# Gated cross attention with a mixture of experts: the value bias added by VectorE, half of the softmax exponentials head by head on ScalarE, and TensorE's loop unrolled by eight

## What was changed

The matmul with a row of ones and the bias is gone from the values; VectorE adds the bias while it takes them from PSUM into vp, and ScalarE applies the Relu in place. The second eight heads are no longer subtracted: ScalarE exponentiates each of them straight from PSUM with the negated maximum as its bias, in eight instructions; the scale 1/sqrt(8) moves into the query weights. The copy of hsT moves from VectorE to ScalarE, the maximum of the first eight heads to the end of VectorE's previous iteration, ahead of hs. In TensorE's order the routing matmuls come after the cross scores, and its loop body holds eight iterations; on GpSimd the masked remainder of k (kx_lo) stands between the two scatters. The diff, without the declarations and the code after the last batch:

```diff
@@ -106,8 +106,7 @@
         bq = sb("bq", [128, DC])
         bq16 = sb("bq16", [128, DC])
         bk = sb("bk", [128, DC])
-        bv_r = sb("bv_r", [128, D], F32R)
-        one_r = sb("one_r", [128, KP + 1], F32R)
+        bv = sb("bv", [128, D])
         maskT = sb("maskT", [KP, KC, S])
         fq = sb("fq", [128, DC, LAT])
         fk = sb("fk", [128, DC, LAT])
...
@@ -412,16 +408,16 @@
         EARLY = 6
         SETUP = 9
 
-        def pipeline(eng, iteration):
+        def pipeline(eng, iteration, step=2):
 
             def live(i):
                 return lambda lag: 0 <= i - lag < B
             lo, hi = LAST + 2, B - 2
             for i in range(-1, lo):
                 iteration(i, i % 2, live(i))
-            with eng.Fori(lo, hi - 1, 2) as i:
-                iteration(i, 0, lambda lag: True)
-                iteration(i + 1, 1, lambda lag: True)
+            with eng.Fori(lo, hi - step + 1, step) as i:
+                for k in range(step):
+                    iteration(i + k, k % 2, lambda lag: True)
             for i in range(hi, B):
                 iteration(i, i % 2, live(i))
 
...
@@ -608,7 +604,7 @@
                     context_keys(0, wk_hi, ctx_hi, start=True)
                     context_keys(0, wk_lo, ctx_hi)
                     context_keys(0, wk_hi, ctx_lo, stop=True).then_inc(s_kpa, 1)
-                    pe.wait_ge(s_vp_b, pos(i))
+                    pe.wait_ge(s_vb, pos(i))
                     if live(3):
                         pe.wait_ge(s_ao, b(3) + 1)
                     context_keys(1, wk_hi, ctx_hi, start=True)
...
@@ -634,15 +630,10 @@
                 def value(c, d):
 
                     o = pa[0:KP, c // 2, (c % 2) * D:(c % 2 + 1) * D]
-                    if d == 0:
-                        mm(o, one_r[:, 0:KP], bv_r[:], start=True, stop=False)
-                    mm(o, ctx_hi[:, u(0), d, c * KP:(c + 1) * KP], wv_hi[:, d, :], start=False, stop=False)
+                    mm(o, ctx_hi[:, u(0), d, c * KP:(c + 1) * KP], wv_hi[:, d, :], start=d == 0, stop=False)
                     mm(o, ctx_hi[:, u(0), d, c * KP:(c + 1) * KP], wv_lo[:, d, :], start=False, stop=False)
                     return mm(o, ctx_lo[:, u(0), d, c * KP:(c + 1) * KP], wv_hi[:, d, :], start=False, stop=d == DC - 1)
 
-                if static and i == 0:
-
-                    pe.wait_ge(s_bv, 4)
                 if live(0):
                     pe.wait_ge(s_kpT0, i + 1)
                     for c in range(2):
...
@@ -670,19 +661,6 @@
                 if live(2):
                     pe.wait_ge(s_exp0, b(2) + 1)
                     keys_on_partitions(0).then_inc(s_T0, 1)
-                if live(3) or live(4):
-                    pe.wait_ge(s_vp_b, i + 1)
-                if live(4):
-
-                    pe.wait_ge(s_route, route(b(4), R_OH))
-                    mm(pa[:, 1, P_EXP:P_EXP + E], tri[:, :], oh[:, u(4), :], start=True, stop=True)
-                    last = mm(pa[:, 1, P_EXP + E:P_EXP + 2 * E], one[:, :], oh[:, u(4), :], start=True, stop=True)
-                if live(3):
-
-                    pe.wait_ge(s_aoT_sb, b(3) + 1)
-                    last = mm(pa[0:S, 1, P_RT:P_RT + E], aoT[:, u(3), :], rwf[:, :], start=True, stop=True)
-                if live(3) or live(4):
-                    last.then_inc(s_rt, 1)
                 if static and i == 1:
 
                     pe.wait_ge(s_fold, 2)
...
@@ -702,6 +680,19 @@
                             last = mm(pm[1][0:KP, c * S:(c + 1) * S], kpT[:, u(0), d, c * KP:(c + 1) * KP],
                                       qpT[:, u(0), d, :], start=d == 0, stop=d == DC - 1)
                     last.then_inc(s_sc, 1)
+                if live(3) or live(4):
+                    pe.wait_ge(s_vb, i + 1)
+                if live(4):
+
+                    pe.wait_ge(s_route, route(b(4), R_OH))
+                    mm(pa[:, 1, P_EXP:P_EXP + E], tri[:, :], oh[:, u(4), :], start=True, stop=True)
+                    last = mm(pa[:, 1, P_EXP + E:P_EXP + 2 * E], one[:, :], oh[:, u(4), :], start=True, stop=True)
+                if live(3):
+
+                    pe.wait_ge(s_aoT_sb, b(3) + 1)
+                    last = mm(pa[0:S, 1, P_RT:P_RT + E], aoT[:, u(3), :], rwf[:, :], start=True, stop=True)
+                if live(3) or live(4):
+                    last.then_inc(s_rt, 1)
                 if live(1):
 
                     pe.wait_ge(s_hsT_sb, b(1) + 1)
...
@@ -719,7 +710,7 @@
 
                     pe.wait_ge(s_xn, i + 2)
                     if live(0):
-                        pe.wait_ge(s_vp_a, i + 1)
+                        pe.wait_ge(s_va, i + 1)
                     for d in range(DC):
                         last = nc.tensor.transpose(pa[:, 0, d * S:(d + 1) * S], xn[:, u(-1), d * 128:(d + 1) * 128],
                                                    ident[0:S, 0:S])
...
@@ -770,7 +761,7 @@
                     for c in range(2):
                         last = nc.tensor.transpose(pa[0:S, 1, c * 128:(c + 1) * 128], avT[:, c * S:(c + 1) * S], ident)
                     last.then_inc(s_avq, 1)
-            pipeline(pe, iteration)
+            pipeline(pe, iteration, 8)
 
             W, X, Y, Z = B - 4, B - 3, B - 2, B - 1
 
...
@@ -1001,17 +992,15 @@
                     a(kpT[:, u(0), 0, :], pa[:, 0, 0:S2], ACT.Relu, bias=bk[:, 0:1]).then_inc(s_kpT0, 1)
                     act.wait_ge(s_kpb, i + 1)
                     a(kpT[:, u(0), 1, :], pa[:, 1, 0:S2], ACT.Relu, bias=bk[:, 1:2]).then_inc(s_kpT, 1)
+                if live(2):
+                    act.wait_ge(s_sub0, b(2) + 1)
+                    a(probs[:, 0:8, :], probs[:, 0:8, :], ACT.Exp).then_inc(s_exp0, 1)
                 if live(3):
                     act.wait_ge(s_aoT, b(3) + 1)
                     a(aoT[:, u(3), :], pm[1][:, 0:S], ACT.Copy).then_inc(s_aoT_sb, 1)
-                if live(2):
-                    act.wait_ge(s_sub0, b(2) + 1)
-                    a(probs[:, 0:8, :], probs[:, 0:8, :], ACT.Exp, scale=float(KPH) ** -0.5).then_inc(s_exp0, 1)
-                if live(0):
-                    act.wait_ge(s_vpa, i + 1)
-                    a(vp[:, u(0), 0:2, :].rearrange("p c n -> p (c n)"), pa[0:KP, 0, :], ACT.Relu).then_inc(s_vp_a, 1)
-                    act.wait_ge(s_vpb, i + 1)
-                    a(vp[:, u(0), 2, :], pa[0:KP, 1, 0:D], ACT.Relu).then_inc(s_vp_b, 1)
+                if live(1):
+                    act.wait_ge(s_hsT, b(1) + 1)
+                    a(hsT[:, u(1), :, :].rearrange("p c s -> p (c s)"), pm[0][:, 0:DC * S], ACT.Copy).then_inc(s_hsT_sb, 1)
 
                 def query(n):
 
...
@@ -1027,22 +1016,31 @@
                     act.wait_ge(s_w, 16 * N_REST)
                     query(0)
                 if live(2):
-                    act.wait_ge(s_sub1, b(2) + 1)
-                    a(probs[:, 8:16, :], probs[:, 8:16, :], ACT.Exp, scale=float(KPH) ** -0.5).then_inc(s_exp1, 1)
+                    act.wait_ge(s_max, 2 * b(2) + 2)
+                    act.wait_ge(s_T1, pos(b(2)))
+                    for h in range(8, H):
+                        last = a(probs[:, h, :], sc4[0:S, h // SH, (h % SH) * S:(h % SH + 1) * S], ACT.Exp,
+                                 bias=mx[:, u(2), h:h + 1])
+                    last.then_inc(s_exp1, 1)
                     act.wait_ge(s_T0, b(2) + 1)
                     act.wait_ge(s_av, pos(b(2)))
                     a(pT[:, 0:8, :].rearrange("p (g j) s -> p g (j s)", g=2), sc4[0:S, 0:2, 0:SH * S], ACT.Copy)\
                         .then_inc(s_pT0, 1)
-                if live(3):
-                    act.wait_ge(s_route, route(b(3), R_NMX))
-                    a(pe_[:, u(3), :], lg[:, u(3), :], ACT.Exp, bias=nmx[:, u(3), :], scale=1.0,
-                      accum_out=zs[:, u(3), :]).then_inc(s_pe, 1)
+                if live(0):
+                    act.wait_ge(s_va, i + 1)
+                    a(vp[:, u(0), 0:2, :], vp[:, u(0), 0:2, :], ACT.Relu).then_inc(s_vp_a, 1)
+                    act.wait_ge(s_vb, i + 1)
+                    a(vp[:, u(0), 2, :], vp[:, u(0), 2, :], ACT.Relu).then_inc(s_vp_b, 1)
                 if live(-1):
                     act.wait_ge(s_nmr, i + 2)
                     if not (static and i < 0):
                         act.wait_ge(s_xnT, i + 1)
                     a(xn[:, u(-1), :], xs[:, u(-1), :], ACT.Identity, bias=nmr[:, u(-1), :], scale=rstd[:, u(-1), :])\
                         .then_inc(s_xn, 1)
+                if live(3):
+                    act.wait_ge(s_route, route(b(3), R_NMX))
+                    a(pe_[:, u(3), :], lg[:, u(3), :], ACT.Exp, bias=nmx[:, u(3), :], scale=1.0,
+                      accum_out=zs[:, u(3), :]).then_inc(s_pe, 1)
                 if live(1):
                     act.wait_ge(s_qkv, b(1) + 1)
                     act.wait_ge(s_s, pos(b(1)))
...
@@ -1073,13 +1071,12 @@
             pipeline(act, iteration)
 
             X, Y, Z = B - 3, B - 2, B - 1
-            scale = float(KPH) ** -0.5
 
```

(110 more changed lines are left out.)

## What the kernel has to compute

```python
qp = relu(layernorm(x) @ Wq + bq)
kp = relu(ctx @ Wk + bk)
vp = relu(ctx @ Wv + bv)                       # 375 x 256 per batch, bias along the features
logits = relu(qp @ kp.T) / sqrt(256) + mask
x = x + tanh(g_xattn) * relu(logits @ vp)

hs = layernorm(x)                              # second half
Q, K, V = hs @ q_w + q_b, hs @ k_w + k_b, hs @ v_w + v_b     # 16 heads, 8 of each used
attn = softmax(Q @ K.T / sqrt(8))              # 112 x 112 for each of 16 heads
ao = attn @ V
mla_out = concat(ao, 0) @ o_w + o_b
probs = softmax(mla_out @ router_w + router_b) # 8 experts
top 2 experts per token, weights normalised
h = gelu(mla_out @ w1[e] + b1[e]) @ w2[e] + b2[e]
x = x + tanh(g_ffn) * (hs + 0.3 * sum of the two weighted h)
```

## Baseline

| | |
|---|---|
| time, median of 3 runs | 714.05 us (712.86 to 714.17) |
| the profiled execution | 714.42 us, span 712.6 us |
| TensorE matmul (PE) busy | 651.0 us, 91% |
| TensorE weight load (PEld) busy | 583.5 us, 82% |
| VectorE (DVE) busy | 483.4 us, 68% |
| ScalarE (ACT) busy | 411.4 us, 58% |
| GpSimd (POOL) busy | 379.3 us, 53% |
| chain that ended last, by engine | PE 89%, DMA 5%, issue 2%, ACT 1%, DVE 1% |

### Its profile

How to read it: one execution, slowest core, us unless ns; L and a number is a source line. 1 busy time by engine, 2 the same in 40 slices (tenths; PEclk the granted TensorE clock), 3 DMA queues, 4 the chain that set the end, 5 groups by cost and what they waited for, 6 DMA issues and landing times.

```text
span 712.6 us, 20127 instructions
## 1 busy us (share of the span) xinstructions
PE 651.0 (91%) x5705; PEld 583.5 (82%) x5706; DVE 483.4 (68%) x1621; ACT 411.4 (58%) x1029; POOL 379.3 (53%) x583
## 2 busy tenths in 40 slices
PE   1999999999999999999999999979799999999920
PEld 1899998899899989998998899844699999999820
DVE  4257888888888888888888888795243433333356
ACT  1367777777777777777777777634244444343300
POOL 2355767766676667676767676653133333333320
PEclk9999999999999999999999999999899999999975
DMA  6255611211121111111111110043544444444589
GB/s 189 97 197 176 241 37 43 63 35 38 38 63 35 38 42 58 35 41 44 53 35 41 46 51 14 15 91 58 171 162 160 163 158 166 154 157 158 183 239 330
DMA packets 57797, 73.25 MB, mean 103 GB/s; under 512 B 7845, under 2 KB 40483, under 8 KB 57635
## 3 DMA queue, kind: packets, MB, share of 16 engines
q1 hardware_dynamic: 40114, 46.41, 21.1%
q10 hardware_dynamic: 12576, 15.35, 6.5%
q0 software_dynamic: 5072, 11.08, 4.7%
HBM read 39.43 MB, written 17.78 MB: 80 GB/s over the span
## 4 chain that ended last, share of the span: by engine, by line
PE 89%; DMA 5%; issue 2%; ACT 1%; DVE 1%; ACTq 1%; POOL 1%; SPq 0%; POOLq 0%; DVEq 0%
PE sc L959 15%; PE pa L596 10%; PE pa L946 8%; PE sc L666 6%; PE pm L702 6%; PE pm L733 6%; PE pm L556 5%; PE pm L710 4%; PE pa L750 4%; PE sc L573 4%; PE pa L641 3%; PE pa L639 3%; PE pa L640 3%; DMA w<-y_d 3%; PE pm L712 2%; PE pa L638 2%
## 5 line engine op out<-in xcount | busy, mean ns | idle before, releaser
L1160 ACT ACTIVATE pT<-pa,b1T 128x128 f32<-128x128 f32 x252 | 72.1, 368 | 107.6 <-PE pa L946 107.5
L1730 POOL DMA_INDIRECT y_d<-vp,kpT x63 | 62.0, 983 | 125.2 <-DVE vp L1575 119.0
L959 PE MATMUL sc<-w,pT 128*128 x504 | 119.4, 380 | 0.7 <-ACT pT L1160 0.5
L959 PEld LDWEIGHTS sc<-w,pT 128*128 128x128 f32 x504 | 91.1, 191 | 11.0 <-issue 1.1
L1570 DVE TENSOR_TENSOR vp<-sc,b 128x256 f32<-128x256 f32 x63 | 26.8, 425 | 96.6 <-PE sc L959 96.6
L1666 POOL TENSOR_SCALAR kx_lo<-k_lo,con 128x112 fp32r<-128x112 f32 x124 | 68.5, 565 | 8.3 <-DVE k_lo L1319 7.2
L946 PEld LDWEIGHTS pa<-pT,w 128*128 128x128 f32 x504 | 67.6, 196 | 4.8 <-issue 1.7
L1657 POOL DMA_INDIRECT rows_d<-row,slots x56 | 55.5, 992 | 29.7 <-issue 24.8
L946 PE MATMUL pa<-pT,w 128*128 128x128 f32 x504 | 68.4, 280 | 1.0 <-DVE pT L1566 0.6
L1239 DVE TENSOR_TENSOR pT<-sc,mx 112x896 f32<-112x896 f32 x60 | 65.5, 1092 | 2.9
L1232 DVE TENSOR_REDUCE mx<-sc 112x8 f32<-112x896 f32 x60 | 64.9, 1082 | 0.5
(11 more groups left out here) (287 smaller groups left out, 1652.9 us busy)
## 6 DMA issues: line engine op xcount, KB each, us to landing
w<-w SPq DMA_DIRECT2D x59, 256.0 KB, 2.4
ctx_in<-in_ctx SPq DMA_DIRECT2D x32, 375.0 KB, 3.1
w<-in_w ACTq DMA_DIRECT2D x4, 2048.0 KB, 10.5
kpT<-rows_d SPq DMA_DIRECT2D x63, 65.0 KB, 1.9
xs<-in_x SPq DMA_DIRECT2D x32, 112.0 KB, 2.0
w<-y_d SPq DMA_DIRECT2D x16, 224.0 KB, 4.6
out<-xb ACTq DMA_DIRECT2D x16, 224.0 KB, 4.5
rows_d<-zrow SPq DMA_DIRECT2D x8, 260.0 KB, 4.7
```

The lines of the kernel that those rows point to most:

```text
L959: last = mm(pt[:, v1, 0:D], hT[:, v1, f, :], w2[:, bass.ds(e, 1), f, :].rearrange("p o f -> p (o f)"), start=f == 0, stop=f == FC - 1)
L1160: last = a(hT[:, v, f, :], pa[:, v, f * TILE:(f + 1) * TILE], ACT.Gelu, bias=b1T[:, bass.ds(e, 1), f:f + 1].rearrange("p o f -> p (o f)"))
```

## Forecast, written ahead of the run

TensorE's issue order was taken to bound the batch stage: 714 us less 12.9 (11.4 for bias matmuls, 1.5 for jumps) plus 2.5 of new waiting gave about 703.5 us, between 699 and 713.

## Timing with the edit

The edit cost 2.5% of the run time.

The changed kernel takes 730.73 us (median of 4 runs, 728.56 to 734.07) against 713.52 us (712.86 to 714.17) for the kernel before: 1.0249 times as long, 95% interval 1.0214 to 1.0284. The prediction was 703.5 us, between 699 and 713. The kernel became slower by 17 us where a gain of 10 was forecast.

A forecast was written before the change was run, and what follows sets the result against it.

The forecast's parts named there:

- this term of the sum: TensorE's loop jumps back 3 times instead of 12; 9 fewer idle stretches of 0.17 us at opening scores give 1.5 us.
- full clock throughout: TensorE between 100 and 400 us: busy for 298.3 of 300 us at full clock.
- the three bias matmuls of a batch: Removed from TensorE's values: 0.119 us of issue each, 11.4 us for 96 of them.
- 0.1 us of new waiting: On TensorE per batch, from ScalarE's fuller queue and maximum ahead of hs: 2 to 3 us over 28 batches.
- The risk that was named: ScalarE's chain becomes longest, avT late for closing transposes: 0.2 us more per batch, near 720 us; chance of slower 0.11.
- the 0.30 assumed: ScalarE's eight exponentials at about 0.30 us each replace one of 0.94 us: 1.5 us more per batch.

## Looking back

### Why the prediction was wrong

**The main cause: TensorE's loop body of eight iterations.** The prediction counted the longer body as a gain, nine small pauses of 0.17 us saved, 1.5 us. With a body of two the changed kernel took 721.4 us instead of 730.7, and the kernel before, given nothing but the body of eight, took 724.25 us instead of 713.34: a loss of 9 to 11 us, more than half of the 17 that the whole change lost. Each of the two jumps back leaves TensorE idle for 3.5 to 3.9 us with no wait that the trace can name, and the instruction queue moves 45 packets instead of 16. Given the body of eight, the kernel before moved 22 of them between 197 and 437 us, inside the loop; with a body of two it moved none there, and with a body of four one, without a pause at its jumps. So the long body is fetched again each time it is run. From iteration 6 to 30 the kernel before ran 3409 matmuls and as many weight loads, 284 an iteration; a body of eight makes about 2270 of these, one of four about 1140. The Trainium skill, "Runtime: NRT & Kernel Launch", section "Instruction fetch mechanics", gives TensorE an instruction memory of 2048 instructions, and says that a taken branch whose target is outside the current window of two pages has to wait until that page is fetched. By the size of the memory the trace agrees: eight pauses, four does not. The step that failed is this term of the sum, in sign and in size: the price of one short jump was read from the profile and carried over to a long one.

**The pause cost more than its length.** For 3.2 us behind the first of them TensorE was granted 0.50 of its clock, where it had 1.00 before, and the opening scores took 0.72 us instead of 0.47. The iteration behind each jump took 15.2 and 15.3 us instead of the 13.8 of its neighbours in the changed kernel, 16.3 and 16.8 instead of 14.0 in the kernel before with the long body. The prediction assumed full clock throughout.

**GpSimd's new order was not looked at.** The prediction did not speak of the second scatter, which now stands behind the masked remainder of k (kx_lo), and so put its price at nothing. The row buffer that it reads may be overwritten only when it has landed, 2.9 to 4.3 us after its issue, and GpSimd copies the next rows right behind it. It waited 40.0 us there in 21 batches of the changed kernel, and the delay went on through GpSimd, ScalarE and VectorE to TensorE's attention matmuls, which waited for the transposed x (xnT). Ahead of the loop one such landing, beside a load of biases of 1 MB, took 4.6 us of waiting and made one batch 18.7 us long. With the two scatters together the changed kernel took 725.1 us instead of 730.7. That GpSimd was 53% busy said nothing on this.

**The routing's new place was not looked at either.** With the loop body back at two and the scatters together the kernel took 714.35 us, 1.0011 times the kernel before: most of the gain of the bias was still missing. The routing matmuls stood behind the cross scores, and VectorE's placing behind the mask, which made the row numbers (slots) late; both scatters waited for slots, kx_lo stood behind the scatters, and TensorE's weight loads waited up to 0.4 us for it in the scores of 11 of 21 batches. With the routing and the placing back ahead of the cross scores and the mask the ratio was 0.9912, 709.8 us beside 714.7 for the kernel before on that chip. With slots late, either kx_lo is late, as with the scatters together, or the landing of the second scatter, as in the changed kernel.

**What was right: TensorE bounds the stage, and the bias matmuls cost it what was said.** The prediction took 0.119 us off for each of the three bias matmuls of a batch, 0.36 us, and added 0.1 us of new waiting. With loop, scatters and routing put back, the stretch of TensorE's order that holds the values took 2.43 us instead of 2.79: 0.36 us, all of it. Of new waiting 0.09 us was found, ahead of the attention matmuls: the transposed x that they need was copied 0.1 us before them and no longer 0.65, since VectorE, which copies it, waited 0.85 us a batch for ScalarE's routing exponential. That this lateness is what costs the 0.09 us is argued from the times, not tried. What the prediction did not have is a dearer jump back: TensorE was idle for 0.25 to 0.31 us at each instead of 0.16, for a reason that no run shows. So iterations without a jump took 13.77 us instead of 14.02 and those with one 14.12 instead of 14.28, and from iteration 6 to 30 that is 334.5 us instead of 339.4, a gain of 4.9 us. At the start of iteration 30 this kernel was 7.1 us ahead of the kernel before, at the end of the profiled executions only 4.2; 1.8 us of the difference went in the experts' matmuls, and why is open.

**Small slips of the reading.** An iteration before took 14.15 us on average, not 14.3. The loop jumped back 11 times and would with the long body jump twice, not 12 and 3 times; the nine saved stay nine. A jump cost more than the 0.17 us of idle time at the scores: a body of four saved six of them and 1.6 us of the batches, 0.26 us each.

**The risk that was named was not the one that came.** The prediction gave 11% to a slower kernel, and named ScalarE's longer chain making avT, the last transposed operand of a batch, late. The eight exponentials took 2.08 us in a row, 0.26 each, a little less than the 0.30 assumed, and with loop, scatters and routing put back ScalarE still waited 48.5 of 300 us for TensorE. In none of the runs did TensorE's waits between 100 and 400 us name avT. The range, 699 to 713, was for a kernel whose jumps stay as cheap as before and whose new orders cost no more than 0.1 us a batch; the long body, the scatter and the routing lay outside it.

### What to carry to other kernels

A loop body that is longer than what the engine keeps of its instructions costs a fetch at each jump. Here the body of eight iterations did and the one of four did not, and the price was nearly 4 us and then half the clock for a while, not the quarter of a microsecond of a short jump. Before unrolling a loop, count its instructions, and afterwards look for idle time laid to "issue" at its head and at the packets of the instruction queue. When an instruction is moved on an engine with time to spare, ask what releases the buffer that it reads and who waits for that release: a DMA issued last in one iteration and waited for first in the next is on the path, however idle its engine.

### What the runs showed of the hardware that was not expected

- A pause of 3.5 us of TensorE, with full clock ahead of it, was followed by 3.2 us at a granted clock of 0.50; the wait of 2.07 us for the normalised x ahead of the loop, again with full clock ahead of it, was followed by 6.1 us at 0.60 on average. The half is 1.2 GHz in place of 2.4; behind the shorter wait it was granted from 96.0 to 98.4 us, at 0.50.
- A body of four iterations is as cheap at its jumps as one of two (about a quarter of a microsecond each), and one of eight leaves TensorE idle for 3.5 to 3.9 us: a step, not a slope. By "Runtime: NRT & Kernel Launch" of the Trainium skill, section "Instruction fetch mechanics", only a window of two pages of 256 instructions each is within reach of a jump without a fetch, so that the body of two, with 568 matmuls and weight loads, would already have paid for one. The trace shows no pause there and, between 197 and 437 us, no packet in the instruction queue; the measurement decides.
- The second scatter landed 2.3 to 2.4 us after its issue where it stood ahead of kx_lo in the kernel before, and 2.9 to 4.3 us after it (median 3.7) where it stood behind. What else the DMA engines carried at that time is the likely reason, but it was not tried.
